# Beginning the first group between the pieces of the weight preparation, and orders with fewer changes of matmul tile size

### What does this kernel compute?

```python
# x: (128, 64, 128); six residual blocks, each on its own layer norm
x = x + L0_attn(LN(x))     # Mamba-2 mixer (D_INNER 256, 4 heads, 16 states, conv 3), then a SiLU MLP
x = x + L0_xattn(LN(x), ctx, ids, pointers)   # 3-wide window, two softmaxes, council weights, gain
x = x + L0_ffn(LN(x))      # BitNet: scale = mean|W|, W ternary, activations 8 bit, GELU
x = x + L1_attn(LN(x))     # causal attention, 16 heads of 8; conv over its output; attention again
x = x + L1_xattn(LN(x), ctx, mask)            # 16 heads of 8
x = x + L1_ffn(LN(x))      # 8 experts, top 2
```

### Which lines change?

The few loads that group 0 needs first (those of the mixer and its MLP) go ahead; all others, with the 1 MB of expert weights, follow behind them, all on SyncE's queue. Chain A of group 0 begins after a short preparation. What is left of the preparation is cut into pieces, put between that chain's steps on VectorE, TensorE and ScalarE; its transposes go to PSUM banks that chain A doesn't use. The orders are new. The 16-column transposes of `attend` become 128-column ones, on a tile padded with zeros.

```diff
@@ ORDER @@
-    "pool": "BAACBAAABAACCAAA",
+    "pool": "BAACAAAABABCCAAA",
-    "tensor": ("CCBABBABACAABCBBCBCAABBCCABACBABBCBACBCCBBACABCCBAABBACBCCBCBCCABBABBBCACBBCBACBCACBBCCBCB"
-               "ACABCCBCBABAACACABCBCBACAACCAAAAAC"),
+    "tensor": ("CCBABABAABCBACBBBCACBABACBABCACBBCBACBCCBBACABCBACBABACBCBCACBCCBBAABBBCCBCBACBACCBCBBCCBA"
+               "BACBCBCCBAAAABCACBCCBCCBACAAAAACAA"),
...
@@ parts and tiles @@
-        mw1 = part("seg", 0, [E, F])
+        mw1 = part("cturn", 0, [E, F])
-        pick32 = part("mix", 0, [4 * P])
-        causT32 = part("mix", 512, [4 * S])
+        pick32 = part("keys", 0, [4 * P])
+        causT32 = part("keys", 512, [4 * S])
-        shs = sb("shs", [P, 2, 2, 2, 8], bf16)
+        shs = sb("shs", [P, 2, 2, P], bf16)
+        def until(chain, label):
+            for at in chain:
+                if at == label:
+                    break
@@ loads @@
...
-        load(mw1[:, :, :], W("L1_ffn_W1").rearrange("e k f -> k e f"), FIRST)
+        load(mw1[:, :, :], W("L1_ffn_W1").rearrange("e k f -> k e f"))
...
@@ sync @@
+            sp.dma_start(xin[:, :, :], x_v[0]).then_inc(sig("x_loaded"), 16)
+            sp.wait_ge(sig("preset"), 2)
             for dst, src in FIRST[::2]:
                 sp.dma_start(dst, src, allow_slow_non_contiguous=True).then_inc(sig("first_loaded"), 16)
-            for dst, src in LOADS[::2]:
-                sp.dma_start(dst, src, allow_slow_non_contiguous=True).then_inc(sig("weights_loaded"), 16)
-            sp.wait_ge(sig("preset"), 10)
-            for dst, src in PADDED:
-                sp.dma_start(dst, src, allow_slow_non_contiguous=True).then_inc(sig("weights_loaded"), 16)
...
+            for dst, src in LOADS:
+                sp.dma_start(dst, src, allow_slow_non_contiguous=True).then_inc(sig("weights_loaded"), 16)
             loads(0)
@@ gpsimd @@
-            alone(chain_a(0))
+            head = chain_a(0)
+            until(head, "A23")
+            pool.wait_ge(sig("setup_done"), 6)
+            alone(head)
@@ vector @@
+            v.wait_ge(sig("act_setup"), 1)
+            v.tensor_scalar(negA[:, :], negA[:, :], -1.0, None, ALU.mult).then_inc(sig("setup_done"), 3)
+            v.wait_ge(sig("setup_done"), 3)
+            def setup():
+                v.wait_ge(sig("weights_loaded"), 16 * NLOADS)
+                v.wait_ge(sig("preset"), 14)
...
+                v.memset(R[:, :, :], 0.0).then_inc(sig("dve_setup"), 1)
+                yield
+                v.tensor_scalar(mb1[:, :], mb1[:, :], W1_SCALE, None, ALU.mult)
+                v.tensor_scalar(mw2[:, :, :], mw2[:, :, :], 1.0 / W1_SCALE, None, ALU.mult)
+                link(v.tensor_scalar(mw1[:, :, :], mw1[:, :, :], W1_SCALE, None, ALU.mult))
+                link(v.tensor_copy(mw1h[:, :, :], mw1[:, :, :]))
+                v.tensor_tensor(mw1l[:, :, :], mw1[:, :, :], mw1h[:, :, :], ALU.subtract)
+                yield
+                v.wait_ge(sig("pe_setup"), 1)
...
+                yield
+                v.wait_ge(sig("pe_setup"), 2)
+                v.tensor_copy(woutT[:, :], PC[:, 0, 0:P])
...
+                yield
+                v.wait_ge(sig("pe_setup"), 3)
+                for x_ in range(2):
+                    v.tensor_scalar(wvo[:, x_, :], PB[:, 1, 256 + x_ * P:256 + x_ * P + P], council[:, x_:x_ + 1], None, ALU.mult)
+                v.memset(mark[:, :], 0.0).then_inc(sig("setup_done"), 3)
+                v.wait_ge(sig("setup_done"), 6)
-            alone(chain_a(0))
+            head, rest = chain_a(0), setup()
+            for label in ("A08", "A10", "A12", "A17", "A19"):
+                until(head, label)
+                next(rest, None)
+            alone(head)
@@ scalar @@
-            for dst, src in LOADS[1::2]:
-                act.dma_start(dst, src, allow_slow_non_contiguous=True).then_inc(sig("weights_loaded"), 16)
-            alone(chain_a(0))
+            head = chain_a(0)
+            until(head, "A11")
+            act.wait_ge(sig("dve_setup"), 2)
+            act.activation(council[:, :], council[:, :], ACT.Exp).then_inc(sig("act_setup"), 1)
+            until(head, "A18")
+            act.wait_ge(sig("setup_done"), 6)
+            alone(head)
@@ tensor @@
-                            ins = tr(PB[S:SHR, 0, S * cc:S * cc + S].bitcast(bf16),
-                                     shs[:, t % 2, cc, :, :].rearrange("p s m -> p (s m)"), identb[:, :])
+                            ins = tr(PB[:, 0, S * cc:S * cc + S].bitcast(bf16), shs[:, t % 2, cc, :], identb[:, :])
-            alone(chain_a(0))
+            head, rest = chain_a(0), setup()
+            for label in ("A08", "A14", "A18"):
+                until(head, label)
+                next(rest, None)
+            alone(head)
```

More of the change, by code:

```diff
@@ L44 @@
 ORDER = {
-    "pool": "BAACBAAABAACCAAA",
-    "vector": ("BACBAACBBBACAAABACBCAAAABABCACBCCAABACCCBCBCCAABCACABBBCCBCBCCCBACBAACCCBACBCAACABCCBAAACC"
-               "AAAAACACABAACCAC"),
-    "scalar": ("CBABAAAACBABBAACABBCACCBBACCABBACCCBBACCAAABABCCCBBCBABBABBCABACBCACBACABCACBBCACACBAAABAA"
+    "pool": "BAACAAAABABCCAAA",
+    "vector": ("BABCACBBAAABCAABACBAAACABABCACCBCAABACCCBBCCCBACAACBBABCCBCBCCACBACBACCACBCBACACABCCAABACC"
+               "AACCAAACAACAACAB"),
+    "scalar": ("CBABAAAABBCABACABBAACBCCBACACBBACCCBABCCAABAACBCCBBCABABBBBCBCAABCCACAABBCACBBACACCAAABBAA"
                "ACAA"),
-    "tensor": ("CCBABBABACAABCBBCBCAABBCCABACBABBCBACBCCBBACABCCBAABBACBCCBCBCCABBABBBCACBBCBACBCACBBCCBCB"
-               "ACABCCBCBABAACACABCBCBACAACCAAAAAC"),
[L52 to L59, removed]
+    "tensor": ("CCBABABAABCBACBBBCACBABACBABCACBBCBACBCCBBACABCBACBABACBCBCACBCCBBAABBBCCBCBACBACCBCBBCCBA"
+               "BACBCBCCBAAAABCACBCCBCCBACAAAAACAA"),
+    "fill_pool": "BAAAAAABABAAA",
+    "fill_vector": "BABABAABBAABAABAAAABABABABAABBABAABABBBBABAABAAABABAAAAAAAAABAAABAB",
+    "fill_scalar": "BABAAABBABAABBAAABBAABBABBAAABAABBBAABBBAABBABABABABABAAAABAAAABBA",
+    "fill_tensor": ("BBABABAABABBBBABAABABABBBBABBABABAABBABBABABBABBBAABBBBBBAABBAABAAABBBAAAAABAABAB"),
+    "drain_pool": "BCBCBC",
+    "drain_vector": "BBCCBCBBBCCBCCCCBBCCBCBCCBCBCCBCCBBCBCBCCCBCCCBCBCCCCBCBCBCCBCCCB",
+    "drain_scalar": "CBBBCBBCCBCBCCCBBCCCBBCCBBCCBCBCBCBBBBCBBCCCBBCCBBCCBBCCBB",
+    "drain_tensor": ("CCBBBCBBCBCCBBCCBCBCBCBCCBBBBCBBCCBCBCBCBCBCBCBCCBBCBBCBCCCBCBCBCBCBCBCBCBCBBCBCBCBCBCCB"),
 }
@@ L382, in program @@
         LOADS = []
-        PADDED = []
         def load(dst, src, to=LOADS):
@@ L389, in program @@
         load(ident[:, :], W("c_ident"), FIRST)
[L390 to L393, removed]
+        load(after[:, :], W("c_after"), FIRST)
+        load(uptot[:, :], W("c_upto"), FIRST)
+        load(seen[:, :], W("c_seen"), FIRST)
+        load(causal[:, :], W("c_causal"))
         load(iota[:, :], W("c_iota"))
-        load(coef[:, :], W("c_coef"))
+        load(coef[:, :], W("c_coef"), FIRST)
         load(pick32[0:SHR, :], W("c_pick"))
@@ L399, in program @@
         load(norm1[:, :], W("L0_attn_norm1_w").rearrange("(k o) -> k o", o=1), FIRST)
[L400 to L407, removed]
+        load(cw_x[:, :, :], W("L0_attn_conv_w")[0:DI, :].rearrange("(c k) w -> k c w", c=2), FIRST)
+        load(cb_x[:, :], W("L0_attn_conv_b")[0:DI].rearrange("(c k) -> k c", c=2), FIRST)
+        load(cw_bc[0:NS, :], W("L0_attn_conv_w")[DI:DI + NS, :], FIRST)
+        load(cw_bc[32:32 + NS, :], W("L0_attn_conv_w")[DI + NS:DI + 2 * NS, :], FIRST)
+        load(cb_bc[0:NS, :], W("L0_attn_conv_b")[DI:DI + NS].rearrange("(k o) -> k o", o=1), FIRST)
+        load(cb_bc[32:32 + NS, :], W("L0_attn_conv_b")[DI + NS:DI + 2 * NS].rearrange("(k o) -> k o", o=1), FIRST)
+        load(dtb[:, :], row(W("L0_attn_dt_bias")), FIRST)
+        load(alog[:, :], row(W("L0_attn_A_log")), FIRST)
         for hh in range(NH):
-            load(dskip[S * (hh % 2):S * (hh % 2) + S, hh // 2:hh // 2 + 1], row(W("L0_attn_D")[hh:hh + 1], S), PADDED)
+            load(dskip[S * (hh % 2):S * (hh % 2) + S, hh // 2:hh // 2 + 1], row(W("L0_attn_D")[hh:hh + 1], S), FIRST)
         load(ngate[:, :], W("L0_attn_norm_gate_w").rearrange("(c k) -> k c", c=2), FIRST)
@@ L413, in program @@
         load(w1m[:, :], W("L0_attn_mlp_w1"), FIRST)
-        load(b1m[:, :], W("L0_attn_mlp_b1").rearrange("(c k) -> k c", c=4))
-        load(w2m[:, :, :], W("L0_attn_mlp_w2").rearrange("(c k) d -> k c d", c=4))
-        load(b2m[:, :], row(W("L0_attn_mlp_b2")))
+        load(b1m[:, :], W("L0_attn_mlp_b1").rearrange("(c k) -> k c", c=4), FIRST)
+        load(w2m[:, :, :], W("L0_attn_mlp_w2").rearrange("(c k) d -> k c d", c=4), FIRST)
+        load(b2m[:, :], row(W("L0_attn_mlp_b2")), FIRST)
         for n_, k in enumerate(("Wqj", "Wkj", "Wvj", "Wqi", "Wki", "Wvi", "Wout")):
@@ L440, in program @@
                     at = ((j * 2 + cc) * 2 + h2) * HD
-                    load(ewo[at:at + HD, :], wo_v[j, cc, h2], PADDED)
+                    load(ewo[at:at + HD, :], wo_v[j, cc, h2])
```

(129 more changed lines are left out.)

37 lines of the change are left out of this document (6 added, 31 removed).

### What does the profiler show before the change?

One profiled execution on the slowest core, in us unless ns is written; L12 is line 12 of the kernel. 1 busy time (PEld: TensorE's weight loads), 2 busy tenths in 40 slices (PEclk: granted clock), 3 DMA queues, 4 the chain that ended last, 5 costly groups with the idle time before them and its releaser, 6 DMA issues.

```text
span 2646.6 us, 76547 instructions
## 1 busy us (share of the span) xinstructions
PE 2209.2 (83%) x30410; PEld 1637.9 (62%) x30410; DVE 1917.4 (72%) x6077; ACT 1141.3 (43%) x2019; POOL 412.9 (16%) x706
## 2 busy tenths in 40 slices
PE   2557788988988888988988898898888898898867
PEld 1335566766666666666666676666666666666655
DVE  4464778787777878787777878777787878777444
ACT  0242544545354443544454454535444354444221
POOL 2121202112111111112120211211111111210000
PEclk9777789898989988898998989898998889898677
DMA  4000000000000000000000000000000000000000
GB/s 107 7 5 7 1 14 6 10 10 2 14 7 14 6 14 6 8 8 6 14 6 14 6 10 10 2 14 7 14 6 14 6 8 8 6 4 6 4 5 5
DMA packets 64090, 27.95 MB, mean 11 GB/s; under 512 B 32600, under 2 KB 62624, under 8 KB 63728
## 3 DMA queue, kind: packets, MB, share of 16 engines
q1 hardware_dynamic: 57120, 20.88, 3.1%
q10 hardware_dynamic: 6608, 1.92, 0.3%
HBM read 18.60 MB, written 4.19 MB: 9 GB/s over the span
## 4 chain that ended last, share of the span: by engine, by line
issue 62%; PE 15%; POOL 10%; DVE 8%; ACT 3%; SPq 1%; POOLq 0%; DMA 0%; DVEq 0%; ACTq 0%
POOL prod L574 2%; POOL rs L527 2%; PE PB L1652 2%; PE PC L1876 2%; POOL room_seg L560 1%; DVE bh L1079 1%; POOL dp L548 1%; POOL dp L552 1%; PE PB L1743 1%; PE PA L1482 1%; DVE h L759 1%; POOL ctxTB L600 1%; POOL acc L612 1%; POOL xb L582 1%; SPq L455 1%
## 5 line engine op out<-in xcount | busy, mean ns | idle before, releaser
L1876 PE MATMUL PC<-mw,room_hidden 128*128 128x128 f32 x2048 | 260.9, 281 | 1.4 <-DVE acc L1205 1.3
L1876 PEld LDWEIGHTS PC<-mw,room_hidden 128*128 128x128 f32 x2048 | 241.4, 193 | 11.7 <-issue 6.0
L1031 DVE TENSOR_REDUCE nmx<-PB 128x16 f32<-128x1024 f32 x128 | 156.5, 1223 | 72.1 <-PE PB L1688 71.6
L1357 ACT ACTIVATE room_turn<-PB 128x512 f32<-128x512 f32 x256 | 138.9, 595 | 118.3 <-PE PB L1711 117.5
L1743 PEld LDWEIGHTS PB<-Vx,room_turn 128*64 128x64 f32 x4096 | 145.4, 151 | 69.1 <-ACT room_turn L1357 42.9
L1205 DVE SCALAR_TENSOR_TENSOR acc<-PC,cwt,acc 128x128 f32<-128x128 f32 x512 | 143.8, 344 | 50.1 <-PE PC L1876 49.4
L1743 PE MATMUL PB<-Vx,room_turn 128*64 128x18 f32 x4096 | 158.2, 222 | 23.2 <-ACT room_turn L1357 23.2
L527 POOL TENSOR_TENSOR rs<-var,mhalf 128x8 f32<-128x8 f32 (+1 forms) x64 | 75.5, 1179 | 577.3 <-DVE var L867 347.2
L1414 ACT ACTIVATE room_hidden<-PC,mb 128x512 f32<-128x512 f32 x128 | 87.7, 685 | 113.0 <-PE PC L1850 112.3
L1353 ACT ACTIVATE shift<-PB 16x256 bf16<-16x256 bf16 x128 | 47.9, 374 | 201.9 <-PE PB L1694 201.4
L1701 PE MATMUL PB<-shift,pick 80*128 80x256 bf16 x512 | 81.4, 283 | 51.8 <-ACT shift L1353 51.8
(11 more groups left out here) (363 smaller groups left out, 5323.7 us busy)
## 6 DMA issues: line engine op xcount, KB each, us to landing
xin<-in_x_dram SPq DMA_DIRECT2D x16, 256.0 KB, 3.2
ctxn<-in_ctx_dram SPq DMA_DIRECT2D x16, 256.0 KB, 2.8
out_dram<-acc SPq DMA_DIRECT2D x16, 256.0 KB, 3.8
idsb<-in_itok_BxS_dram SPq DMA_DIRECT2D x32, 64.0 KB, 2.7
maskE<-in_mask_Bx1xSxS_ff_dram SPq DMA_DIRECT2D x16, 128.0 KB, 3.3
room_seg<-in_L_ffn_W_dram SPq DMA_DIRECT2D x1, 1024.0 KB, 8.1
w_in<-in_L_attn_W_in_dram SPq DMA_DIRECT2D x1, 274.0 KB, 2.8
w1m<-in_L_attn_mlp_w_dram ACTq DMA_DIRECT2D x1, 256.0 KB, 5.3
```

Source lines behind the costliest of these rows:

```text
L1031: v.tensor_reduce(nmx[:, t % 2, :], PB[:, :, :].rearrange("p k (a s) -> p (k a) s", s=S), AX.X, ALU.max, negate=True).then_inc(sig("shift_ ...
L1357: act.activation(PT[:, t % 2, q, :, :].rearrange("p a s -> p (a s)"), PB[:, q, :], ACT.Exp).then_inc(sig("PT_ready"), 1)
L1876: ins = mm(PC[:, 2, tile(t)], hid[:, e % 2, c_, tile(t)], mw2[:, 2 * e + c_, :], start=(c_ == 0), stop=(c_ == 1))
```

### What were the times without the change?

| | before |
|---|---|
| median of 3 runs | 2651.2 us (2635.71 to 2658.03) |
| the profiled execution | 2648.69 us, span 2646.6 us |
| mean granted TensorE clock | 0.881 of full speed |
| PE (TensorE matmuls) busy | 2209.2 us, 83% of the span |
| DVE (VectorE) busy | 1917.4 us, 72% |
| ACT (ScalarE) busy | 1141.3 us, 43% |
| POOL (GpSimd) busy | 412.9 us, 16% |

### What was predicted before the run?

The prediction took one chain, the first group's, to bound the kernel at the start. From 2651 us it took 16.5 us at the start and 8 us in the loop, giving 2627 us, range 2598 to 2656.

### Did it help?

Change in run time: +0.33%.

The changed kernel takes 2656.85 us (median of 20 runs, 2653.08 to 2662.26); the kernel before takes 2647.36 us in the same comparison (20 runs, 2635.71 to 2661.15). The ratio is 1.0033, 95% interval 1.0018 to 1.0048: a third of a per cent slower, where 2627 us were forecast.

A forecast was written before the change was run, and what follows sets the result against it.

The forecast's parts named there:

- 16.5 us gained at the start: Start of the kernel: the first group's chain begins 33 us earlier, 16.5 us are put back, 16.5 us remain gained.
- 8 us gained in the loop: Loop: full-width transposes and new orders give 0.5 us a group, 8 us in all; called the least certain term.
- the chain of the first group begins at 18.5 us: Start: 15.6 us for the early loads plus 3 us of preparation, so the first group's chain begins 33 us earlier.
- the short preparation: Start, between the early loads' landing and the first group's chain: claimed to take 3 us.
- it waits 2 us for the other weights: First group's chain: later loads leave through one queue and land at 41 us, 2 us after the chain gets there.
- The first piece: First group's chain, ahead of the step that feeds the decay: 6 us of work that waits for all later loads.
- The piece with the experts' weights: First group's chain: 6 us of work on the experts' weights covers about 2 us of waiting and costs 4 us.
- The piece with the scales of the ternary weights: First group's chain: this work hides behind the gate's matmuls.
- the copies of the transposed weights: First group's chain, where VectorE has just stopped waiting: the transposes' copies cost 3.5 us.
- the last product: First group's chain, last item of the preparation put back onto it: costs 1 us.
- The sentence on the other side: Loop: new orders make an engine stand before unready steps, 2 us in each of 16 groups, ending at about 2667 us.

### Why was the prediction wrong?

The forecast had two terms: 16.5 us gained at the start, and 8 us gained in the loop from wider transposes and new orders. The first was right to about 1 us, the second had the wrong sign, and 2627 us were forecast where 2656.85 us came, with 2647.36 us for the kernel before.

The start, step by step (the rest of the weight preparation is done in pieces between the steps of the first group's chain). Forecast: the chain of the first group begins at 18.5 us; it began at 15.38, since the early loads, without the 1 MB of expert weights, had landed at 13.42 and not at 15.6, and the short preparation took 2 us, not 3. Forecast: it waits 2 us for the other weights, which come at 41 us; it waited 2.8 us, until 38.74. The first piece, the sums, scalings and copies of those weights, took the 6 us of the forecast. The piece with the experts' weights was to cost 4 us and cost 4.7 by the gate's first matmuls (59.63 us, where the kernel before had them at 82.70), though by another path: VectorE was through with it (46.32 to 53.05 us) 0.5 us after the decay that the chain waits for was ready (52.47), but the decay itself was late, since GpSimd's products for it took 4.4 us beside that piece instead of 2.3. The piece with the scales of the ternary weights (59.43 to 63.45 us) lay, as said, beside the matmuls of the gate; the copies of the transposed weights took 3.3 us instead of 3.5 and the last product 0.6 instead of 1. At the end of the chain the gain was 17.8 us and not 16.5: it began 3.1 us earlier than forecast, and lost 1.8 us more on its way than the pieces were to cost. That the two traces show just 16.6 us up to the loop (364.58 against 347.95 us) is in part luck, since 1.2 us of the gain were gone again in the fill stage. The reading by which a piece costs what it puts on the one chain, and nothing where the engine was waiting, held.

The step that failed is "the full-width transposes and new orders should give 0.5 us a group, 8 us in all". The 0.5 us were not worked out from any row. In the profiled executions an iteration of the loop went from 151.4 to 153.9 us. The main cause of the measured time is the new set of loop orders: with the loop's four strings as before, and all else of the change kept, the kernel took 0.9933 of the time of the kernel before (0.9899 to 0.9968), against 1.0033 for the whole change, so the loop's orders cost about 1.0%, 26 us (17 to 37), and the rest of the change gives 17.8 us. That rest is the early start, the wide transposes and the new orders of the fill and drain stages; in the traces the drain stage is 6 us shorter with its new orders. No run separates these three.

What the orders do wrong lies mostly in the last sixth of an iteration (24.7 of 151.4 us). With only the part behind chain A's 8-bit activations put back on all engines, the ratio was 0.9969; with only the part ahead of it, 1.0019. That the loss sits in this part is shown by the runs; which steps in it cause it is read from the traces, and no run moved them alone. In the new part VectorE takes the experts' relu and weighted sum between the row maxima of the BitNet layer, whose scale all the rest of chain A waits for: from the hidden layer's last part to the last maximum it took 4.5 us instead of 2.7, and where TensorE's clock was near full the last maximum was done 13.0 us after the activations instead of 11.0. From the activations to the statistics of the chain's output the changed kernel needs 26.1 us and the kernel before 24.7, and 23.9 with that part alone put back. Part of these three figures is the clock: in stretches at a granted clock of 0.97 or more it is 25.0 to 25.3 us with the new part, and 23.8 to 24.3 with the old one. VectorE begins the next group's chain A only behind those statistics, so this is paid in each of the 14 iterations.

The forecast priced the orders by what they were to save on TensorE (4096 weight loads of 32x64 tiles, which are held back 57.6 us in all) and did not read what they move on VectorE. The saving was not there: after the change the same wait is 60.1 us. The wide transposes are not the cause either: with the 16-column ones put back the ratio was 1.0045 (1.0022 to 1.0069), no better. The sentence on the other side, engines that stand before steps that aren't ready, 2 us a group and 2667 us, was right in kind and about in size: the loop's orders cost 26 us in 14 iterations, 1.9 us each, and in the stretch behind the activations VectorE is as busy as before (19.1 against 19.2 us) and waits 1.2 us longer. The range's upper end, 2656 us, was just short of the time.

What stays open is the part ahead. By the runs it costs 0.14 to 0.36%, with intervals that overlap. In the traces it is 1.1 us longer after the change, but it was longer still in a profiled execution with the old strings. In these traces it goes rather with the granted clock over the loop: 0.91 before, 0.90 after, 0.88 with the old strings put back. Why an execution gets the one or the other was not tested, nor why the kernel with the rest of the change and the same loop orders has a lower mean clock than the kernel before (0.851 to 0.871 against 0.871 to 0.884).

### What carries over to other kernels?

Work that must be done once can be put between the steps of a first chain that mostly waits: price each piece by the wait that it fills, from the timeline of that chain alone. Price a new order on every engine, and first on the one that carries the chain from one iteration to the next: a step of another chain put between two links of it can be paid in every iteration (here 2.0 us at the row maxima, of which 0.9 us came back behind them). Orders of several engines are one set; to find a bad part, cut all of them at a point where both sets have done the same steps, and don't swap one engine's string.

### What did the runs show of the hardware that was not expected?

One and the same kernel takes times that go with its clock. The kernel with the loop's old strings and the early start had spans of 2654.5 us at a mean granted clock of 0.851 and 2615.0 us at 0.871, in nine runs; the changed kernel stayed within 2650.9 to 2660.1 us at 0.863 to 0.870. In the traces the granted clock of a stretch is 1.00 or 0.50 and nothing else, which are the levels of 2.4 and 1.2 GHz; a mean between them is a mixture. In one iteration of the changed kernel the expert matmuls of 512 columns start 0.22 us apart at 1296.41 us and 0.43 us apart from 1297.22 us on. The Trainium skill, "TensorE: Matmul & The Clock Gate", What's actually happening, has the clock at full or at half rate and at nothing between; the trace agrees, with 0.22 and 0.43 us.

Iterations of one and the same loop come in distinct lengths, which go with the clock. With the old orders ahead of the activations and the new ones behind them they take 150.2 to 150.4 us or 156.9 to 157.6 us and nothing between (the last one 147.3). Two of them in a row, from statistics to statistics, with the busy times of PE, PEld, DVE, ACT and POOL and the granted clock:

```profile
1194.72:1351.67 156.95, 137.44 (x1900) 102.84 (x1901) 117.99 (x375) 71.14 (x126) 25.36 (x43) 0.87 0.03 9
1351.67:1501.98 150.31, 130.04 (x1899) 99.18 (x1900) 118.55 (x374) 70.94 (x126) 25.29 (x43) 0.92 0.04 9
```

VectorE's work is the same; the clock is 0.87 in the one and 0.92 in the other. So one pair of iterations doesn't compare two kernels.

GpSimd was slowed beside VectorE. At the start the last two of GpSimd's four products for the decay ran while VectorE scaled the experts' weights, and took 3.2 us together, 1.6 us each, where one takes 0.61 us in the loop. Whether VectorE was slowed by GpSimd isn't shown: of its two scalings of 128x2048 weights beside those products one took 1.21 us, as before the change (1.22), and the other 1.63, and the cast behind them took 1.52 instead of 1.23 us though GpSimd was done by then.

Swapping one engine's loop string for its older version costs far more than the whole change: 10.7% for VectorE alone, 5.8% for VectorE and TensorE together.
